# Moving 36 DRAM-to-DRAM weight casts to other steps of the attention stage

## The edit

In the attention loop the number of casts issued at step `s` comes from a list of steps. Before, it was 1 at each step below 48 with `s % 4` of 0, 1 or 3. After, it is 1 at steps 4, 6, 8, 10, at steps 16 to 26 with `s % 4` not 3, at steps 32 to 58 with `s % 4` not 3, and at 60 and 61. The total stays 36, the order of the tiles too, and the counts in the other stages are as they were.

```diff
+QPC = ([4, 6, 8, 10] + [s for s in range(16, 28) if s % 4 != 3]
+       + [s for s in range(32, 64) if s % 4 != 3][:23])
...
                 if b % 4 == 3 and gq < 2:
                     h2 = h + 8
                     g.dma_start(wq[h2 % 8][:, :], wq_d.ap()[h2, :, :]).then_inc(s_wq[h2 % 8], 16)
-                precast((s < 48) * (s % 2 + (s % 4 == 0)))
+                precast(int(s in QPC))
                 if gq == 3 and hh == 3:
                     q = b % 4
                     g.dma_start(wo[q][:, :], wo_d.ap()[q, :, :]).then_inc(s_wo[q], 16)
```

## The computation

```python
# x: (4, 4096, 2048) f32
q, k, v = x @ wq.T, x @ wk.T, x @ wv.T          # 16 query heads, 4 key/value heads of 128
q, k = rope(q), rope(k)
def step(kv, inp):                              # decayed linear attention, per head
    qi, ki, vi = inp
    scores  = (qi @ ki.T) * diag
    o       = scores @ vi + (qi * q_dec) @ kv
    kv      = blk * kv + (ki * k_dec).T @ vi
    return kv, o
x = layernorm(x + o @ wo.T)
# mixture of 8 experts, top 1, and a shared expert
e   = argmax(x @ router_w);  xs = x * sigmoid(max(x @ router_w))
out = (silu(xs @ gate_w[e]) * (xs @ up_w[e])) @ down_w[e]
out = out + (silu(x @ shared_gate_w) * (x @ shared_up_w)) @ shared_down_w
x = layernorm(x + out)
```

## Where the time went without the edit

| what | us |
|---|---|
| median of 3 runs (2747.63 to 2994.32) | 2749.17 |
| span of the profiled execution, slowest core (core 2; its own time isn't on record) | 2757.3 |
| spans of the other cores | 2729.6 to 2751.0 |
| TensorE matmul busy, core 2 | 2617.8 (95%) |
| key and value projections end, attention stage begins, about | 274 |
| last query projection ends, about | 601 |
| cast of one tile, issue to landing in the attention stage, median | 13.8 |
| store of attention output, issue to landing, median (longest) | 8.9 (41.7) |
| load of a quarter of the output weights, issue to landing, median | 16.5 |

### One profiled run, no edit

One profiled execution on the slowest core, in us unless ns is written; L12 is line 12 of the kernel. 1 busy time (PEld: TensorE's weight loads), 2 busy tenths in 40 slices (PEclk: granted clock), 3 DMA queues, 4 the chain that ended last, 5 costly groups with the idle time before them and its releaser, 6 DMA issues.

```text
span 2757.3 us, 52361 instructions; the slowest of 8 cores (2729.6 to 2757.3 us)
## 1 busy us (share of the span) xinstructions
PE 2617.8 (95%) x16663; PEld 1555.7 (56%) x16814; DVE 727.9 (26%) x1472; ACT 534.1 (19%) x899; POOL 486.4 (18%) x762
## 2 busy tenths in 40 slices
PE   5999889899999999999799999999999799999998
PEld 2444334344554444444577777777777577776443
DVE  2542657564443211111001101111100000000765
ACT  0010444443443000000011111111111011110211
POOL 1000445340001011111211212111121121110100
PEclk8999999999999999999999999999999899999999
DMA  8979989487777757659999999999998999999763
GB/s 148 174 119 110 136 136 123 99 175 204 206 212 144 139 130 153 145 131 131 189 197 197 196 199 198 192 184 193 193 187 278 228 197 202 201 205 211 249 183 122
DMA packets 153963, 483.61 MB, mean 175 GB/s; under 512 B 17056, under 2 KB 70688, under 8 KB 144800
## 3 DMA queue, kind: packets, MB, share of 16 engines
q0 software_dynamic: 78080, 346.63, 71.0%
q1 hardware_dynamic: 75648, 133.63, 15.5%
HBM read 670.77 MB, written 135.56 MB: 292 GB/s over the span
## 4 chain that ended last, share of the span: by engine, by line
PE 83%; DMA 12%; SPq 2%; issue 1%; ACT 1%; DVE 1%; POOL 0%; ACTq 0%; DVEq 0%; POOLq 0%
PE pb L621 35%; PE pb L537 15%; PE pb L479 7%; PE pb L682 7%; PE pb L436 5%; PE pb L370 4%; DMA o_s<-ost 4%; PE pb L372 4%; SPq L1418 2%; DMA hT<-he_s 2%; DMA dw<-sd 2%; DMA xw<-xw 1%; DMA y_s<-yst 1%; PE pbh L602 1%; DMA ch<-pc_s 1%
## 5 line engine op out<-in xcount | busy, mean ns | idle before, releaser
L621 PE MATMUL pb<-ch,xsT 128*128 x5888 | 757.7, 271 | 18.6 <-DMA ch<-eg 11.7
L621 PEld LDWEIGHTS pb<-ch,xsT 128*128 128x128 bf16 x5888 | 563.5, 96 | 198.6 <-issue 42.4
L537 PE MATMUL pb<-x1T,sgw 128*128 128x512 bf16 x1999 | 446.0, 379 | 3.3 <-DVE pre L808 0.7
L621 PE MATMUL pb<-ch,hT 128*128 x2944 | 375.6, 273 | 29.4 <-DMA hT<-he_s 19.8
L621 PEld LDWEIGHTS pb<-ch,hT 128*128 128x128 bf16 x2944 | 285.6, 97 | 118.9 <-issue 39.2
L537 PEld LDWEIGHTS pb<-x1T,sgw 128*128 128x128 bf16 x2048 | 198.1, 98 | 230.4 <-issue 0.9
L955 DVE TENSOR_TENSOR hb<-sge,pb 128x256 bf16<-128x256 f32 x192 | 76.9, 410 | 717.4 <-ACT sge L1107 710.1
L436 PE MATMUL pb<-xT,wq 128*128 128x512 bf16 x1002 | 238.4, 389 | 1.7 <-issue 0.2
L479 PE MATMUL pb<-wo,o_t 128*128 128x512 bf16 x963 | 219.4, 379 | 6.4 <-DMA wo<-wo 3.2
L1283 POOL DMA_DIRECT2D ch<-eg x192 | 101.6, 530 | 608.8 <-PE pb L621 553.6
L682 PE MATMUL pb<-dw,hsb 128*128 128x512 bf16 x878 | 192.6, 379 | 0.9
(11 more groups left out here) (145 smaller groups left out, 2058.7 us busy)
## 6 DMA issues: line engine op xcount, KB each, us to landing
ch<-eg POOLq DMA_DIRECT2D x192, 512.0 KB, 22.2
ch<-pc_s POOLq DMA_DIRECT2D x118, 512.0 KB, 22.4
ch<-ed POOLq DMA_DIRECT2D x74, 512.0 KB, 18.2
pc_s<-eg POOLq DMA_DIRECT2D x64, 512.0 KB, 14.3
pc_s<-ed POOLq DMA_DIRECT2D x54, 512.0 KB
xres<-xt SPq DMA_DIRECT2D x16, 1024.0 KB, 7.8
out<-outb SPq DMA_DIRECT2D x16, 1024.0 KB, 5.8
y_s<-yst SPq DMA_DIRECT2D x88, 128.0 KB, 17.8
```

Source lines behind the costliest of these rows:

```text
L537: m = t.matmul(pb[2 * r + m2][:, :], sgw[(2 * f + m2) % 6][:, dc * 128:(dc + 1) * 128], x1T[tb][:, dc * 512:(dc + 1) * 512], start=dc == 0 ...
L621: m = t.matmul(pb[i // 2][:, o:o + 256], lhs(w, k), ch[c % 24][:, bass.ds(offs[w], 256)], start=k == 0 and i % 2 == 0, stop=k == 15, skip_ ...
```

## A guess before measuring

TensorE was taken to bound the attention stage, except where output buffers wait for stores. A gain of 25 us less 6 us given back made 19 us off: 2730 us predicted, range 2711 to 2750 us.

## On the chip

The kernel needs nearly the same time, 0.33% more.

The kernel after takes 2758.58 us (median of 10 runs) against 2749.89 us before in the same rounds: ratio 1.0033, 95% interval 1.0023 to 1.0044. It is slower by a small and measurable amount. The slowest profiled core (core 1) has a span of 2759.8 us.

The account below looks back on a forecast made before the run.

Parts of the forecast that it names:

- stores bound the stage where casts crowd: Attention stage: TensorE bounds it except where six output buffers, covering some 27 us, run dry behind stores to DRAM.
- A gain of 25 us from casts taken out of the first 32 steps: Attention stage: of a 31 us ceiling, 25 us was taken as gain, since an earlier backlog stays.
- stated ceiling of 31: Attention stage: the most to be gained, from 24.1 us of TensorE waits and some 7 us of slow clock.
- The price of the slow clock: Attention stage, after each stall: a matmul costs 0.206 us against 0.193, about 3 us a stretch, some 7 us in all.
- a backlog of the stage before: Attention stage: backlog left by the preceding stage stays, so 25 us was taken instead of 31.
- a cast costs at most 3 us of DMA time: Attention stage: six casts and three query weight loads fit in 27 us of DMA time, so at most 3 us each.
- A backlog of up to 12 us over the whole stretch: From 533 to 600 us: 79 us of DMA work in 67 us leaves up to 12 us over.
- The forecast's own sum: From 533 to 600 us: 11 casts at 33 us on top of 46 us make 79 us of DMA work in 67.
- half of the backlog reaches TensorE, 6 us: Late attention stage: about half of up to 12 us reaches TensorE through stores or output weights, giving back 6 us.
- The strongest way to the other side: Steps 48 to 61: casts hold up stores, output weights and first output tiles, a stall as long as those removed; 2757 us.

## Afterwards

### Why the prediction was wrong

Main cause: of the 36 casts, the 11 that the change puts at steps 48 to 61 run beside the loads of the output weights and overload the DMA engines there. With these 11 taken out of the attention stage it takes 303.9 us instead of 338.9 (mean of the eight cores), so they cost 35.0 us; having 13 instead of 24 casts in the first 32 steps saves 332.7 - 303.9 = 28.8 us. The difference, 6.2 us, is most of the 8.7 us that the kernel lost, and nearly all of the 6.7 us by which the mean span of its cores grew.

- **That stores bound the stage where casts crowd** was right. ScalarE can't refill one of six output buffers until its store has landed, and before the change a longest store took 35.5 to 43.6 us. With the late casts out, none of over 30 us and no stall was left.
- **A gain of 25 us from casts taken out of the first 32 steps** was right in mechanism and near in size on the mean of the cores, 28.8 us, but in part by luck. On core 2, from whose rows it was summed, the stage takes 303.8 us instead of 342.0 with the early casts thinned and none late: 38.2 us, more than the stated ceiling of 31. The price of the slow clock was too small: it was summed over two stretches as 7 us, but the chain of waits of that core has a third long store between them:

```profile
352.20 36.53 DMA o_s<-ost
```

  and over the whole of 275 to 533 us a matmul costs 227.64/1113 = 0.2045 us, against 256.36/1335 = 0.1920 us on core 1 after the change: 1113 x 0.0125 = 14 us, which with the waits of 24.1 us makes the 38. Nor did a backlog of the stage before take anything off: after the change TensorE is busy for 69.69 of 70 us from 275 to 345 us, at full clock.
- **That a cast costs at most 3 us of DMA time** was the first step that decided the miss. It divided 27 us of DMA time by nine transfers issued between 400 and 440 us. What those engines moved in that window stands in the DMA view of the kernel before:

```profile
q0 software_dynamic: 308, 3.15, 58.6%
```

  3.15 MB are six tiles of 0.524 MB, not nine, so a tile took 0.586 x 40 / 6 = 3.9 us; the rest moved outside the window. From 445 to 500 us of the kernel after, where that queue has casts alone, it is 0.773 x 55 us for 4.85 MB, or 4.6 us a cast:

```profile
q0 software_dynamic: 292, 4.85, 77.3%
```

- **A backlog of up to 12 us over the whole stretch** followed from it and was too small. The forecast's own sum, 11 casts on top of 46 us of other DMA work in 67 us, gives 11 x 4.6 + 46 = 97 us, 30 us over, with the price measured here. Summed by groups of four steps it also shows where. A quarter of the output weights takes 0.654 x 57 us for 3 quarters, 12.4 us each (kernel before, core 1, 533 to 590 us):

```profile
q0 software_dynamic: 433, 6.31, 65.4%
```

  Four steps, of about 4.6 us each like a cast by chance, take 18.4 us. Three casts (13.8 us) and one quarter (12.4 us) are 26.2 us of work, 7.8 us over even before the stores. The change does this from step 51 to step 61, and from 533 to 600 us the DMA share is 0.98. Before, the same stretch had one quarter in 18.4 us, and room (a DMA share of 0.69).
- **That half of the backlog reaches TensorE, 6 us,** was the second step that failed, and the forecast gave no reason for the half: the 11 casts cost 35.0 us, as much as a whole backlog of 30 us and some more. The two errors multiply: 30 us instead of 12, and all of it instead of half. All eight cores wait 27.4 to 31.1 us for the decayed state behind unfinished stores, and matmuls after each gap run at a lower granted clock (0.232 us each against 0.190: 161 x 0.042 = 6.8 us). The six buffers hide about 27 us of one store's landing (without the late casts stores of up to 29.8 us caused no wait). That in a lasting overload this cover is used up once, as every store behind is late too, is inferred.
- **The strongest way to the other side**, a stall at steps 48 to 61 as long as those removed, at 2757 us, is what happened, except that the output weights were not held up much: TensorE waits 2.0 to 4.1 us for them over the eight cores, against 2.3 to 4.2 us before. The forecast named this way and left it outside its range of 2711 to 2750 us.

The rival explanation, that the stall comes from the length of the casts' packets, was tested for itself. The DMA engines do take packets of the two queues in turn: in a stall of the kernel before, 162 from one and 162 from the other in 26 us. But with the casts' packets cut from 32768 to 4096 bytes the stage after the change was no shorter (350.2 us against 338.9) and the casts' queue held the engines for the same share (88.8% against 88.4%). That leaves the work as the cause of the overload. It does not settle by which way the overload reaches the stores, as the output weights still moved in packets of 16384 bytes and the stores took turns with these. In the kernel before, the same cut did shorten the stage, by 10.0 us (13.3 on cores 0 to 3), and the time was 0.9966 of before (0.9950 to 0.9983), so packets had a part in the early stalls.

Moving the 11 casts out did not bring 35 us either. In the shared expert they made it 21.2 us longer (and the projection 5.4), in the output projection 20.4 us, and there the kernel took 0.9984 of before (0.9967 to 1.0001). With five left late and six in the projection it took 0.9958 (0.9919 to 0.9996). So the casts' DMA time has a price wherever it is put in these three stages; which place is the cheapest was not settled. In the projection the late transfers are the loads of the residual tiles, for which VectorE waits 43.6 us instead of 13.3.

The Trainium skill, page "DMA: Bandwidth & Descriptors", section "Queues, rings and completion order", says that each DMA engine goes round the queues it has work for and switches at packets. The traces agree: 162 packets against 162, and 1466 against 1468 with short ones. The section also puts a packet at 9 to 17 descriptors typically. Here the packets that take turns are single rows or single 32768-byte pieces, so by this count a store needs some nine turns on each engine, and the measurement decides. Its section "Issuing engines are not separate DMA queues" says that transfers end up on the same 16 engines whichever engine starts them; here the stores of the sync engine were late, on engines that GpSimd's casts and loads kept 0.98 busy.

### What to carry to other kernels

Sum the DMA time that a piece of background work takes where you put it, over a stretch as short as the buffers cover, and with everything else that is loaded there; a share averaged over the stage hides the overload. Take the price of a transfer from bytes moved and the share of its queue, in a window that has this kind alone, not from the number issued. When a crowd is thinned in one place, look for the place that receives it: here stalls of 12 to 27 us in all became one of 27 to 31.

### What the runs showed of the hardware that was not expected

A cast of 128 x 2048 elements from DRAM to DRAM ran as 16 packets of 32768 bytes, one for each DMA engine, where the tensor written is contiguous: 4.6 us each on the mean from 445 to 500 us of the kernel after, 4.8 in a stall of the kernel before. With 64 elements of gap behind each row it ran as 128 packets of 4096 bytes, and in the same stretch of the kernel after took 0.625 x 55 us for 4.70 MB, 0.48 us a packet: 3.8 us of every engine for a cast against 4.6, no longer though eight times as many packets. The turns between two queues go by packets and not by bytes: in 26 us of a stall one queue moved 2.65 MB and the other 0.15 MB, with 162 packets each.
